# Two stages of a two-layer transformer kernel reordered: the attention steps of the second layer, and the prologue of the first

## The edit

In `attention1` TensorE makes V before the column sums; ScalarE takes the first probabilities before the copy of the sums, and probs_hi before vals_hi; VectorE adds the probabilities before it scales the values. The gates and products of a group are spread, one half a step, over two steps, some in other steps than before; vals_lo of the last two steps goes from GpSimd to VectorE; the residual follows two steps after its product. In the prologue of layer 0 the k stack of the first half is loaded from ScalarE's queue, `rotate` and the split of its result go behind the scores of the second head, and the splits of K and of the gate weights change places in the queues.

```diff
--- before.py
+++ after.py
@@ -167,6 +167,15 @@
         tiles = buf[:].rearrange("p (b t) d -> p b (t d)", t=2)
         return tiles[:, b.n] if isinstance(b.n, int) else tiles[:, bass.ds(b.n, 1)].rearrange("p o n -> p (o n)")
 
+    def load_stack(eng, a, m, i):
+
+        for r in range(2):
+            for c, part in enumerate(((0, 0, 1), (0, 1, 0))[i]):
+                src = qk_dram[a.par, i, part, m].rearrange("(j r d) s -> r d j s", r=2, d=16)[r]
+                row = 64 * r + 16 * c
+                dst = (qst[r], kst)[i]
+                eng.dma_start(dst[row:row + 16, 4 * m:4 * m + 4].bitcast(F32), src).then_inc(stacked[m], 16)
+
     block = ctx.enter_context(nc.Block())
 
     @block.sync
@@ -189,18 +198,16 @@
             sp.sem_inc(wait_done, 1)
             for i in range(2):
                 sp.wait_ge(stored[i][a.par], in_scratch)
-                for r in range(2):
-                    for c, part in enumerate(((0, 0, 1), (0, 1, 0))[i]):
-                        src = qk_dram[a.par, i, part, m].rearrange("(j r d) s -> r d j s", r=2, d=16)[r]
-                        row = 64 * r + 16 * c
-                        dst = (qst[r], kst)[i]
-                        sp.dma_start(dst[row:row + 16, 4 * m:4 * m + 4].bitcast(F32), src).then_inc(stacked[m], 16)
+                load_stack(sp, a, m, i)
 
         def restack(a):
             to_scratch(a)
-            load_half(a, 0)
-            if isinstance(a.n, int) and a.n == 0:
+            if first_batch(a):
+                sp.wait_ge(stored[0][0], 16)
+                load_stack(sp, a, 0, 0)
                 load_half(a, 1)
+            else:
+                load_half(a, 0)
 
         def store_x2(b):
             done = b.n + 1 if isinstance(b.n, int) else sp.snap(b.n + 1)
@@ -317,8 +324,8 @@
         def e_turn(b, h):
             pe.wait_ge(exp_ok, 16 * b.n + h + 1)
             wait(pe, eTlo_ok, 16 * b.n + h - 1)
-            if first_batch(b) and h == 0:
-                pe.wait_ge(wlo_dve, DN_LO + 3)
+            if first_batch(b) and h < 2:
+                pe.wait_ge(wlo_dve, DN_LO + h)
             out = psT[h % 2]
             pe.transpose(out[:, 0:P], e[:, h % 4, 0:P], t["ident"][:])
             pe.transpose(out[:, P:2 * P], e[:, h % 4, P:2 * P], t["ident"][:])
@@ -329,6 +336,8 @@
             if h == 0:
                 pe.wait_ge(plo_ok[2], b.n + 1)
                 wait(pe, ctxn_ok, b.n)
+                if first_batch(b):
+                    pe.wait_ge(wlo_dve, DN_LO + 2)
             g, hh = h // 8, h % 8
             vb = slice(hh * P, hh * P + P)
             o, q = g * S, h % 4
@@ -389,13 +398,14 @@
             x_turn(a)
             proj_qk(a, 0)
             proj_qk(a, 1)
-            rotate()
 
         def step(h, b, a, before):
             if b is not None:
                 scores(b, h)
                 if h % 2 == 0:
                     up(b, h // 2)
+                if first_batch(b) and h == 1:
+                    rotate()
             if h % 2 == 1:
                 late = lagging(h, 3, b, before)
                 if late:
@@ -477,11 +487,16 @@
             act.activation(t["ident_r"][:], t["ident"][:], ACT.Copy).then_inc(whi_ok, 1)
             act.activation(t["mask_r"][:], mask, ACT.Copy).then_inc(whi_ok, 1)
             qk_hi(a, 0)
+            qk_hi(a, 1)
             act.wait_ge(gate_in, 16)
             act.activation(w["up_hi"][:, 0].rearrange("p c n -> p (c n)"), raw_gate.rearrange("p c n -> p (c n)"), ACT.Copy).then_inc(whi_ok, 1)
-            qk_hi(a, 1)
             lin_hi(0)
+            act.wait_ge(stored[1][0], 16)
+            act.wait_ge(zeroed, 2)
+            load_stack(act, a, 0, 1)
             lin_hi(1)
+
+        def down_weights_hi():
             for i in range(4):
                 act.wait_ge(rotated, i + 1)
                 act.activation(pair(w["dn_hi"], i), psW[i][:], ACT.Copy, scale=1.0 / 32.0).then_inc(whi_ok, 1)
@@ -511,6 +526,8 @@
                     gate_tanh(b, h // 2)
                 else:
                     hid_hi(b, h // 2)
+                if first_batch(b) and h == 1:
+                    down_weights_hi()
             if before is not None and h == 2:
                 finish(before, 0)
             late = lagging(h, 2, b, before)
@@ -622,12 +639,12 @@
             fold_down(0, 0)
             fold_down(0, 1)
             qk_lo(a, 0)
+            qk_lo(a, 1)
             fold_down(1, 0)
-            qk_lo(a, 1)
+            gate_weights_lo()
             fold_down(1, 1)
             fold_down(2, 0)
             fold_down(2, 1)
-            gate_weights_lo()
 
         def finish(b, part):
             if part == 0:
@@ -1346,6 +1363,7 @@
 QUADS = 4
 STEPS = 64
 MIXED_BY = 58
+LATE = 62
 RECENT = 4
 
 
@@ -1424,7 +1442,7 @@
     tanh_ok, gf_ok, prod_ok, pool_sum, dve_sum = (sem(n) for n in ("tanh_ok", "gf_ok", "prod_ok", "pool_sum", "dve_sum"))
     x2_dma, out_stored = t["x2_dma"], sem("out_stored")
     tiles = lambda z, g, h: z[:, 4 * g + 2 * h:4 * g + 2 * h + 2].rearrange("p t d -> p (t d)")
-    gate_step = (51, 55, 59, 61)
+    gate_step, product_step = (50, 53, 57, 61), (55, 59, 64, 67)
     block = ctx.enter_context(nc.Block())
 
     def real(n):
@@ -1480,7 +1498,7 @@
 
         pool.memset(ones[:].bitcast(F32), 1.0).then_inc(ones_ok, 1)
         for n in range(STEPS + 3):
-            if real(n - 3):
+            if real(n - 3) and n - 3 < LATE:
                 values_lo(real(n - 3))
             for m in range(gathers_by(n - 1), gathers_by(n)):
                 gather(m)
@@ -1490,10 +1508,9 @@
             if n == 54:
                 pool.wait_ge(x2_dma, 16 * 9)
             for g in range(3):
-                if n == 56 + 4 * g:
-                    residual(g, 0)
-                if n == 57 + 4 * g:
-                    residual(g, 1)
+                for h in range(2):
+                    if n == min(product_step[g] + 2 + h, STEPS + 2):
+                        residual(g, h)
 
     @block.tensor
     def _(pe):
@@ -1558,8 +1575,8 @@
                 queries(real(n))
                 keys(real(n))
             if real(n - 2):
+                values(real(n - 2))
                 column_sums(real(n - 2))
-                values(real(n - 2))
             if real(n - 3):
                 out_proj(real(n - 3))
             if real(n):
@@ -1628,14 +1645,14 @@
             if real(n):
                 queries_hi(real(n))
                 keys_hi(real(n))
+            if real(n - 1):
+                first_probs(real(n - 1))
             if real(n - 2):
                 copy_sums(real(n - 2))
             if real(n - 1):
-                first_probs(real(n - 1))
+                probs_hi(real(n - 1))
             if real(n - 2):
                 values_hi(real(n - 2))
-            if real(n - 1):
-                probs_hi(real(n - 1))
             for head in range(4, NH):
                 if split_step(head) == n:
                     weights_hi(head)
@@ -1693,10 +1710,14 @@
                                              first[:, 256 * b:256 * b + 256], ALU.mult, ALU.add)
             m.then_inc(probs_ok, 1)
 
-        def gate(g):
-            for h in range(2):
-                dve.wait_ge(tanh_ok, 2 * g + h + 1)
-                dve.scalar_tensor_tensor(tiles(f, g, h), th[:, h], 1.0, tiles(f, g, h), ALU.add, ALU.mult).then_inc(gf_ok, 1)
+        def last_values_lo(s):
+            dve.wait_ge(vshi_ok, s.n + 1)
+            dve.wait_ge(vslo_ok, s.n)
+            dve.tensor_tensor(vslo[:, s.n % 2], vs[:], vshi[:, s.n % 2].bitcast(F32), ALU.subtract).then_inc(vslo_ok, 1)
+
+        def gate(g, h):
+            dve.wait_ge(tanh_ok, 2 * g + h + 1)
+            dve.scalar_tensor_tensor(tiles(f, g, h), th[:, h], 1.0, tiles(f, g, h), ALU.add, ALU.mult).then_inc(gf_ok, 1)
 
         def product(g, h):
             dve.wait_ge(acc_ok, 12 + g + 1)
@@ -1704,7 +1725,7 @@
             dve.scalar_tensor_tensor(tiles(f, g, h), tiles(f, g, h), 0.5, tiles(s1, g, h), ALU.mult, ALU.mult).then_inc(prod_ok, 1)
 
         first_weights_lo(0)
-        for n in range(STEPS + 4):
+        for n in range(STEPS + 5):
             if real(n - 1):
                 row_max(real(n - 1))
             if real(n - 2):
@@ -1718,16 +1739,18 @@
             if real(n):
                 queries_lo(real(n))
                 keys_lo(real(n))
+            if real(n - 1):
+                add_probs(real(n - 1))
             if real(n - 2):
                 scale_values(real(n - 2))
-            if real(n - 1):
-                add_probs(real(n - 1))
+                if n - 2 >= LATE:
+                    last_values_lo(real(n - 2))
             for g in range(4):
-                if n == gate_step[g] + 1:
-                    gate(g)
-                if n == 55 + 4 * g:
-                    product(g, 0)
-                    product(g, 1)
+                for h in range(2):
+                    if n == gate_step[g] + 1 + h:
+                        gate(g, h)
+                    if n == product_step[g] + h:
```

(1 more changed line is left out.)

## What the kernel has to compute

```python
x = L0_attn_x
xn = _layernorm(x)
s = _L0_attn_ref(xn, Wq, Wk, Wv, Wo)
g = _silu(_L0_ffn_ref(xn, W1, W2, W3))      # hidden = fwht(silu(xn W1.T) * (xn W3.T)); out = hidden W2.T
x = x + s * g
xn = _layernorm(x)
# _L1_attn_ref:
scores = jnp.einsum('bhqd,bhkd->bhqk', q, k) / jnp.sqrt(128.0)
probs = jax.nn.softmax(scores, axis=-1)
values = jnp.einsum('bhqk,bhkd->bhkd', probs, v)
s = values.transpose(0, 2, 1, 3).reshape(b, s, 2048) @ w_o
g = _silu(_L1_ffn_ref(xn, router_w, router_bias, w_gate, w_up, w_down, sw_gate, sw_up, sw_down))
return x + s * g
```

## The kernel as it stood

| | before |
|---|---|
| median of 3 runs | 1321.89 us (1320.39 to 1324.16) |
| the profiled execution | 1320.27 us, span 1318.4 us |
| PE busy | 1196.3 us, 91% |
| PEld (weight load) busy | 1084.7 us, 82% |
| DVE busy | 932.7 us, 71% |
| ACT busy | 773.4 us, 59% |
| POOL busy | 604.5 us, 46% |
| mean granted TensorE clock | 0.973 |

### Profiler output for the unedited kernel

One profiled execution on the slowest core, in us unless ns is written; L12 is line 12 of the kernel. 1 busy time (PEld: TensorE's weight loads), 2 busy tenths in 40 slices (PEclk: granted clock), 3 DMA queues, 4 the chain that ended last, 5 costly groups with the idle time before them and its releaser, 6 DMA issues. The chain is left out here.

```text
span 1318.4 us, 27091 instructions
## 1 busy us (share of the span) xinstructions
PE 1196.3 (91%) x8306; PEld 1084.7 (82%) x8307; DVE 932.7 (71%) x2168; ACT 773.4 (59%) x2228; POOL 604.5 (46%) x486
## 2 busy tenths in 40 slices
PE   4899999999996669799999996999999999999995
PEld 3899999999996457699999985888887888888885
DVE  6666666666665698477777765777777777777776
ACT  3565556556564437244444435777777777777773
POOL 6111111111112232666666633777667758776622
PEclk8999999999999779899999998999999999999999
DMA  7222022022111920666566694433323322232200
GB/s 226 68 65 89 18 73 88 26 63 88 39 50 33 392 95 1 198 177 178 178 178 176 176 137 114 114 56 66 45 48 69 58 39 37 39 42 38 48 17 32
DMA packets 96934, 121.12 MB, mean 92 GB/s; under 512 B 14416, under 2 KB 84688, under 8 KB 96848
## 3 DMA queue, kind: packets, MB, share of 16 engines
q1 hardware_dynamic: 68672, 77.59, 17.9%
q0 software_dynamic: 26112, 40.39, 17.4%
q10 hardware_dynamic: 2064, 2.10, 0.4%
HBM read 84.12 MB, written 35.91 MB: 91 GB/s over the span
## 5 line engine op out<-in xcount | busy, mean ns | idle before, releaser
L1474 POOL DMA_INDIRECT x<-y_scratch,slots x128 | 205.5, 1606 | 30.8 <-issue 27.5
L1255 POOL DMA_INDIRECT xg<-xn_scratch,ids x160 | 152.3, 952 | 108.7 <-DVE hid_r L1320 95.0
L711 POOL TENSOR_TENSOR hlo<-hid,hhi 128x256 fp32r<-128x256 f32 x64 | 47.3, 739 | 322.8 <-ACT hhi L465 322.8
L1277 PE MATMUL psGr<-xT,wgu 128*128 128x128 f32 x1280 | 171.9, 278 | 3.0 <-issue 2.4
L1277 PEld LDWEIGHTS psGr<-xT,wgu 128*128 128x128 f32 x1280 | 156.6, 193 | 5.6 <-issue 3.6
L1469 POOL TENSOR_TENSOR vals_lo<-vals,vals_hi 128x512 fp32r<-128x512 f32 x64 | 99.9, 1562 | 99.3 <-ACT vals_hi L1608 99.3
L1582 ACT ACTIVATE e<-psS,negmax 128x256 f32<-128x256 f32 x256 | 117.8, 472 | 43.7 <-DVE negmax L1654 43.6
L448 ACT ACTIVATE raw_gate_or_e<-psS,negmax 128x128 f32<-128x128 f32 x128 | 47.1, 368 | 153.4 <-DVE negmax L604 149.2
L1654 DVE TENSOR_REDUCE negmax<-psS 128x2 f32<-128x512 f32 x128 | 87.7, 690 | 34.0 <-PE psS L751 32.4
L1297 ACT ACTIVATE xT<-psXr 128x256 f32<-128x256 f32 x160 | 61.5, 384 | 72.4 <-PE psXr L1268 72.3
L1286 PE MATMUL psDr<-expert_w,hid_r 128*128 x320 | 97.2, 385 | 0.5 <-DVE hid_r L1320 0.5
(11 more groups left out here) (291 smaller groups left out, 4229.2 us busy)
## 6 DMA issues: line engine op xcount, KB each, us to landing
y_scratch<-y SPq DMA_DIRECT2D x160, 128.0 KB
expert_w<-in_experts SPq DMA_DIRECT2D x4, 3072.0 KB, 24.6
scratch_or_raw<-in_heads SPq DMA_DIRECT2D x16, 512.0 KB, 3.6
q_stack<-qk_scratch SPq DMA_DIRECT2D x96, 64.0 KB, 2.4
k_stack<-qk_scratch SPq DMA_DIRECT2D x96, 64.0 KB, 2.3
qk_scratch<-qch SPq DMA_DIRECT2D x8, 512.0 KB, 2.9
qk_scratch<-kch SPq DMA_DIRECT2D x8, 512.0 KB, 3.2
xg<-xn_scratch,ids POOLq DMA_INDIRECT x160, 3.1
```

What stands on the lines that cost most here:

```text
L1255: pool.indirect_dma_start(xg[:, n % RING], None, routed["xn_dram"], bass.IndirectOffsetOnAxis(ap=ids[:, n:n + 1], axis=0)).then_inc(gather ...
L1277: m = pe.matmul(psG[b.k % 2][:, P * j:P * (j + 1)], wgu[:, b.k % 2, 256 * c + P * j:256 * c + P * (j + 1)], xT[:, b.k % 2, c * P:(c + 1) * ...
L1474: pool.indirect_dma_start(f[:, tile], None, routed["y_dram"], bass.IndirectOffsetOnAxis(ap=routed["slots"][:, tile, k:k + 1], axis=0), com ...
```

## Measured

Run time went down by 1.6%.

| | before | after |
|---|---|---|
| median | 1321.18 us (1320.39 to 1324.16) | 1300.93 us (1299.38 to 1303.42) |
| ratio after to before | | 0.9844, 95% interval 0.9822 to 0.9867 |
| span of the profiled execution | 1318.4 us | 1299.5 us |
| start of the second attention's first queries | 800.8 us | 802.8 us |
| from there to the start of the last step's queries (63 steps) | 487.6 us | 469.9 us |

A fourth run of the kernel before brings its median from 1321.89 to 1321.18 us. The change is faster by 1.6%, about 20 us, where 12.5 us were forecast. By the two traces 17.7 us come from the 63 steps and 3.2 us from the end, and 2.0 us are lost ahead of the second attention; that is the 18.9 us between the two spans. The second attention starts in fact at 800.8 us before the change, earlier than the 820 us given with the profile.

What follows compares the result with a forecast made beforehand. The prediction took TensorE to set the pace in the second attention. Its terms, 11 + 2.5 - 1 = 12.5 us gained, took 1321.9 to 1309.4 us, range 1304 to 1317 us.

Steps and rivals of the forecast that it cites:

- That the second attention is bound by TensorE, with one wait to take away: Second attention: TensorE is busy 96 to 98 of every 100 us, missing mainly psC's 19.0 us wait for probs_lo.
- The middle: Second attention's steps before the end: psV first covers the column sums' waits for probs_lo, less a new wait; 11 us gained.
- The forecast's 13.7 us for 21 waits: Second attention: idle time of the column sums' waits for probs_lo, without the last two, to be covered by psV; 13.7 us.
- a new wait of the output projection for vals_lo: Second attention: later column sums delay vals_lo, only 0.93 us ahead of psO, so part becomes a wait; 2.7 us off.
- The end: Last steps: spread gates and products, last vals_lo on VectorE, psV inside the last two probs_lo waits; 2.5 us gained.
- The prologue: Layer 0's start: k stack loads earlier, gate matmuls only to about 29 us, rotation enters the busy stream; 1 us lost.

## Afterwards

### Why the prediction had the direction and missed the size

**The main cause.** The kernel got faster, 1321.2 to 1300.9 us, because TensorE no longer waits for the low part of the probabilities (probs_lo, VectorE) before the column sums, and not for the low part of the values (vals_lo, GpSimd) in its place. With only the new orders of TensorE, ScalarE and VectorE inside the second attention's steps, the kernel took 1301.4 us, against 1322.7 us for the kernel before in runs taken with it (ratio 0.9844), all of the gain. TensorE's order alone (V ahead of the column sums) gave 1313.2 us, the order of the two others alone 1312.0 us, against the same 1322.7 us.

**That the second attention is bound by TensorE, with one wait to take away: right.** The wait went from 19.0 us to 1.0 us, and from 900 to 1200 us TensorE went from 96 to 98 of every 100 us busy to 100.

**The middle (63 of the 64 steps of the second attention), forecast at 11 us gained: wrong in size; it was 17.7 us.** This is the step that failed, in two terms.
- The wait for probs_lo was priced at its idle time, 0.77 us in each of the 12 steps in which GpSimd splits head weights. Such a step took 8.45 us and an ordinary one 7.44 us: the wait cost 1.01 us. Overlapping matmuls start 0.23 us apart but are recorded as 0.39 us long, and idle time is counted from the end of the last, which hides 0.16 us; the first one behind the wait takes 0.08 us more. The forecast's 13.7 us for 21 waits has 13.5 us of idle time in 20 steps ahead of the last step's start, and 0.2 us behind it. By the step lengths the same 20 waits were worth 12 x 1.01 + 3 x 1.11 + 2.75 (five late steps) = 18.2 us.
- 2.7 us were taken off for a new wait of the output projection for vals_lo, which was to come later behind the later column sums. Only 0.04 to 0.15 us appeared in the 12 steps, under 1 us in all, and vals_lo ended sooner in its step, at 4.47 instead of 4.68 us. That fear was justified for TensorE's order alone: there vals_lo ended at 5.00 us, the output projection waited for it 0.31 us in each of the 12 steps and 2.0 us at the end, and the steps stayed at 8.01 us. The forecast missed that the new ScalarE order takes this wait away again: probs_hi and the first probabilities no longer stand behind the later copy of the sums, so head_hi, head_lo and the vals_lo behind them come sooner.

**The role of the order on ScalarE and VectorE: not seen.** The forecast gave this order no term of its own. Alone it was worth 0.83%. VectorE's probs_lo takes 0.68 us undisturbed. When GpSimd's split of head weights (head_lo, 2.40 us) has started first, probs_lo ends 0.55 us behind head_lo's end: 0.55 us in the kernel before, 0.55 with the new ScalarE and VectorE order, 0.56 with head_hi moved ahead alone, 0.55 with the whole change. The Trainium skill, "SBUF — State Buffer", section "Who interferes with whom", states that a VectorE instruction with two SBUF inputs contends with a GpSimd instruction that reads SBUF, and that order of issue decides who blocks; this case's traces agree: with TensorE's order alone head_lo came 0.5 us behind probs_lo's start, and probs_lo took 0.68 us. So in the steps with head_lo the time at which it starts sets the time of probs_lo, and ScalarE's order sets that of head_lo. Making head_lo short, 32 of its 1024 columns, made steps of 8.45 us into steps of 7.44 to 7.57 us. Starting it 0.8 us sooner, with nothing else changed, made them 7.66 us and the kernel 1315.9 us, against 1325.1 us for the kernel before in runs taken with it.

**The end, forecast at 2.5 us: about right in size (3.2 us), wrong in cause, so the size is in part luck.** The forecast gave it to the spread gates and products, to vals_lo on VectorE, and to V covering the last two waits for probs_lo. Without the spread and without vals_lo on VectorE the end took 26.5 us, with them 26.8 us, and 30.0 us before: those parts gave nothing. In the steps ahead of the end the spread took 0.27 us off one step. V ahead of the column sums, alone, cut the two waits from 3.18 and 2.09 to 2.44 and 1.10 us, but the end took 30.5 us. The order of ScalarE and VectorE alone gave 26.9 us. At the same clock of 1.00 in the steps of the end, TensorE's waits there fell from 6.9 us before to 3.9 us with that order alone, so the gain is in that order. Its size is less sure: the end took 30.0 to 33.0 us in the five kernels without this order and 26.5 to 26.9 us in the three with it, one trace of each.

**The prologue, forecast at 1 us lost: not contradicted, with both parts smaller than thought.** Alone, the new prologue gave a ratio of 1.0012 (0.9999 to 1.0025), from no loss to 3 us. The k stack's loads went out at 22.55 us instead of 24.11 us, but the first gate matmuls, forecast to move from 30.6 to about 29 us, started at 30.3 us (30.7 us with the new prologue alone). Against the mean of six kernels with the old prologue, whose first scores started between 29.9 and 31.7 us, the scores came about 1.0 us sooner (an estimate). From the first scores to the second batch's transpose it took 23.4 to 23.6 us instead of 21.7 to 21.8 us. So 1.7 to 1.8 us are lost there for about 1.0 us won ahead of it, 0.7 us in sum by this estimate. The 2.0 us by which the second attention started later in the profiled run do not measure it: its first queries started between 800.8 and 803.5 us in six kernels whose prologue was the old one, and at 802.8 and 803.1 us with the new one.

**The range, 1304 to 1317 us,** was missed by 3 us at its lower end. Nothing in the sum allowed for a wait that costs a third more than it shows.

### What to carry to other kernels

Price a wait of a pipelined TensorE from the distance between the starts of two like steps, one with it and one without, and not from the idle time beside the instruction. Where VectorE and GpSimd both read SBUF, ask first when GpSimd's long instruction starts and what releases it; moving its release may be worth as much as covering the wait. When queues of several engines are reordered together, test each order alone: here TensorE's order alone moved the wait elsewhere, the order of the two others alone shortened it (0.77 to 0.30 us), and only both removed it.

### What the runs showed of the hardware

- A wait of 0.77 us between overlapping matmuls lengthened its step by 1.01 us, as told above.
- An instruction of VectorE may be held up although it is recorded as starting first. Before the change, in a step behind one with head_lo, probs_lo starts at 917.90 us and lasts 2.83 us; vals_lo of GpSimd starts at 918.30 us, lasts 1.87 us, and probs_lo ends 0.56 us behind it. GpSimd's gather had run since 917.32 us. So the recorded starts do not tell which of the two goes first.
- Where TensorE idled in the last 25 us, the granted clock fell in some traces: to a mean of 0.66 over 5 us (part of them at 1.2 GHz, the rest at 2.4 GHz), after waits of 3.17 and 1.95 us, with 33.0 us from the last step's start to the end, in the kernel with head_hi moved ahead alone. The kernels with head_lo shortened and with the new prologue alone, whose end is the old one too, had the same 0.66 over 5 us and took 32.6 and 31.0 us. The kernel before had nearly the same waits, 3.18 and 2.09 us, at a clock of 1.00 until the last 5 us, and took 30.0 us. With like waits the end thus took up to 3.0 us longer where the clock fell, and the traces do not show what decides it.
